# Combine loads turned rows from the edge stage, and takes its second normalisation's sums elsewhere

## The edit

Attend: after VectorE has read the turned rows in PSUM, ScalarE copies them once more, whole (adding one to the rows, the offset that combine added to its stored shifts before), into a new tile, and SyncE stores it to a new table of 512 KB a unit. TensorE's next transposes also wait for that copy.

Combine: the turned rows are loaded from the table. ScalarE no longer normalises the rows, TensorE no longer turns them; ScalarE casts the high part from the loaded tile, and GpSimd takes the residual, ahead of its power in the step. The residual of the turned attention rows goes from GpSimd to VectorE, which reads PSUM, now in two buffers; ScalarE's copy for it is gone. VectorE's add becomes two instructions that also sum their rows; a small instruction makes the negative mean of them. ScalarE squares the rows less their mean, with a sum, and adds the epsilon. The statistics instructions are gone.

```diff
...
                             late.back(1).wait_dma(sp, sc_out)
                         sp.dma_start(edge_tiles(K.score_tab, late), sc[late.s][:]).then_inc(sc_out[late.s], 16)
+                    near = st.back(1)
+                    if near.valid():
+                        near.wait(sp, F_copied, DC)
+                        sp.dma_start(K.turned(near.j), xnF[near.s][:].rearrange("p h c r -> p (h c r)")
+                                     ).then_inc(xT_out[near.s], 16)
                 sweep(sp, NU, 6, 3, body, cycle=6, reach=2)
                 for s in range(2):
+                    sp.wait_ge(xT_out[s], 16 * (NU // 2))
                     sp.wait_ge(vj_out[s], 16 * (NU // 2))
...
                         if not (st.static and st.j == 0):
                             pe.wait_ge(T_low, st.j * DC)
+                            pe.wait_ge(F_copied, st.j * DC)
                         for c in range(DC):
...
                         for c in range(DC):
                             nc.scalar.copy(xnT[st.s].high[:, c, :], psT[c][:]).then_inc(T_high, 1)
+                        st.wait_dma_free(act, xT_out)
+                        for c in range(DC):
+                            dve_read = st.j * DC + c + 1
+                            act.wait_ge(T_low, dve_read)
+                            nc.scalar.activation(xnF[st.s][:, :, c, :], psT[c][:].rearrange("p (h r) -> p h r", h=2),
+                                                 ACT.Identity, bias=K.one[:]).then_inc(F_copied, 1)
                     if st.ahead(1).valid():
...
                 def load(st):
                     slot = st.slot(8)
-                    st.wait_free(sp, S["x1"], slots=8)
+                    st.wait_free(sp, S["Tl"], slots=4)
+                    sp.dma_start(xT[st.slot(4)][:].rearrange("p c r -> p (c r)"),
+                                 K.turned(half_unit(st)).rearrange("p (h f) -> h p f", h=2)[st.s]
+                                 ).then_inc(xT_in[st.slot(4)], 16)
+                    st.wait_free(sp, S["x1"], HT, slots=8)
                     sp.dma_start(xt[slot][:], half_rows(A["x"], st)).then_inc(x_in[slot], 16)
...
 
                 def body(st):
-                    a, b, d = st.back(2), st.back(3), st.back(5)
+                    a, d = st.back(2), st.back(5)
                     if st.static and st.j == 0:
                         gather(st)
                     if st.ahead(1).valid():
                         st.ahead(1).wait_free(pool, S["gs"], HT, slots=8)
                         gather(st.ahead(1))
+                    if st.valid():
+                        st.wait(pool, S["Th"])
+                        nc.gpsimd.tensor_tensor(xnT[st.s].low[:], xT[st.slot(4)][:], xnT[st.s].high[:], ALU.subtract
+                                                ).then_inc(S["Tl"], 1)
                     if d.valid():
...
                         d.wait(pool, S["rs"])
                         nc.gpsimd.tensor_tensor(mb[d.s][:], nm[d.s][:], rs[d.s][:], ALU.mult).then_inc(S["mb"], 1)
-                    if b.valid():
-                        b.wait(pool, S["Nh"])
-                        b.wait_free(pool, S["F"])
-                        nc.gpsimd.tensor_tensor(qnT[b.s].low[:], qnF[b.s][:], qnT[b.s].high[:], ALU.subtract
-                                                ).then_inc(S["Nl"], 1)
                     dif_of = st.back(1)
...
                     e = st.back(8)
                     if d.valid():
-                        d.wait(dve, S["F"])
-                        nc.vector.tensor_tensor(x1[d.slot(4)][:], xt[d.slot(8)][:], psF[:], ALU.add).then_inc(S["x1"], 1)
+                        dve.wait_ge(S["F"], d.j + 1).then_inc(K.dve_waits, 1)
+                        for n in range(HT):
+                            nc.vector.tensor_tensor_reduce(
+                                out=x1[d.slot(4)][:, n, :], in0=xt[d.slot(8)][:, n, :], in1=psF[:, n, :], scale=1.0,
+                                scalar=0.0, op0=ALU.add, op1=ALU.add, accum_out=total[d.s][:, n:n + 1]
+                                ).then_inc(S["x1"], 1)
                     if e.valid():
...
                         nc.vector.scalar_tensor_tensor(out=psQ[a.s][:], in0=ex[a.s][:], scalar=1.0, in1=psQ[a.s][:],
                                                        op0=ALU.min, op1=ALU.max).then_inc(S["phi"], 1)
-                    if st.valid():
-                        st.wait(dve, S["Th"])
-                        nc.vector.tensor_tensor(xnT[st.s].low[:], psT[:], xnT[st.s].high[:], ALU.subtract
-                                                ).then_inc(S["Tl"], 1)
                     if d.valid():
-                        d.wait(dve, S["x1"])
-                        for n in range(HT):
-                            nc.vector.bn_stats(bn[d.s][:, n, :], x1[d.slot(4)][:, n, :]).then_inc(S["bn"], 1)
+                        d.wait(dve, S["x1"], HT)
+                        d.wait_free(dve, S["mb"])
+                        nc.vector.tensor_scalar(nm[d.s][:], total[d.s][:], -1.0 / D, None, ALU.mult).then_inc(S["nm"], 1)
                     if a.valid():
                         a.wait(dve, S["phi"])
                         nc.vector.tensor_tensor(pk[a.s][:], psQ[a.s][:], rowwise(K.ksum[:], [P, HT, D]), ALU.mult
                                                 ).then_inc(S["pk"], 1)
-                    if d.valid():
-                        dve.wait_ge(S["bn"], (d.j + 1) * HT).then_inc(K.dve_waits, 1)
-                        for n in range(HT):
-                            nc.vector.bn_aggr(mv[d.s][:, n, :], bn[d.s][:, n, :]).then_inc(S["mv"], 1)
                     if a.valid():
                         a.wait(dve, S["pk"])
                         nc.vector.tensor_reduce(nrm[a.s][:], pk[a.s][:].rearrange("p t (h d) -> p t h d", h=MH),
                                                 AX_X, ALU.add).then_inc(S["nrm"], 1)
-                    if d.valid():
-                        d.wait(dve, S["mv"], HT)
-                        nc.vector.tensor_scalar(ve[d.s][:], mv[d.s][:, :, 1], EPS, None, ALU.add).then_inc(S["ve"], 1)
-                        nc.vector.tensor_scalar(nm[d.s][:], mv[d.s][:, :, 0], -1.0, None, ALU.mult).then_inc(S["nm"], 1)
                     if a.valid():
...
                                                 .to_broadcast([P, HT, MH, MC]), ALU.mult).then_inc(S["qn"], 1)
                     if b.valid():
+                        b.wait(dve, S["Nh"])
+                        nc.vector.tensor_tensor(qnT[b.s].low[:], psN[b.s][:], qnT[b.s].high[:], ALU.subtract
+                                                ).then_inc(S["Nl"], 1)
                         b.wait(dve, S["Oh"])
                         nc.vector.tensor_tensor(oT[b.s].low[:], psO[:], oT[b.s].high[:], ALU.subtract
                                                 ).then_inc(S["Ol"], 1)
-                shifts = K.stat[:].rearrange("p u (t a) -> p u t a", a=2)[:, :, :, 1]
-                nc.vector.tensor_scalar(shifts, shifts, 1.0, None, ALU.add).then_inc(stat_shifted, 1)
                 sweep(dve, 2 * NU, 8, 8, body, cycle=8)
...
                 def body(st):
                     q, b, f, m, e = st.back(1), st.back(3), st.back(4), st.back(6), st.back(7)
-                    if st.valid():
-                        st.wait(pe, S["xn"], HT)
-                        if not_first(st):
-                            pe.wait_ge(S["Tl"], st.j)
-                        turn(psT, xn[st.s], st).then_inc(S["T"], 1)
                     if q.valid():
...
                     if b.valid():
                         b.wait(pe, S["qn"])
-                        if not_first(b):
-                            pe.wait_ge(S["Nh"], b.j)
-                        turn(psN, qn[b.s], b).then_inc(S["N"], 1)
+                        b.wait_free(pe, S["Nl"])
+                        turn(psN[b.s], qn[b.s], b).then_inc(S["N"], 1)
                         b.wait(pe, S["o"])
...
                         f.wait(pe, S["Ol"])
                         if not_first(f):
-                            pe.wait_ge(S["x1"], f.j)
+                            pe.wait_ge(S["x1"], f.j * HT)
                         bias(psF[:])
...
             @block.scalar
             def _(act):
-                def normalise(st):
-                    st.wait_free(act, S["xn"], HT)
-                    nc.scalar.copy(mr[st.s][:], K.stat_half(st)).then_inc(S["mr"], 1)
-                    st.wait_dma(act, x_in)
-                    st.wait(act, S["mr"])
-                    st.wait_free(act, S["T"])
-                    for n in range(HT):
-                        nc.scalar.activation(xn[st.s][:, n, :], xt[st.slot(8)][:, n, :], ACT.Identity,
-                                             scale=mr[st.s][:, 2 * n:2 * n + 1], bias=mr[st.s][:, 2 * n + 1:2 * n + 2]
-                                             ).then_inc(S["xn"], 1)
-
                 def body(st):
                     a, b, d, m = st.back(1), st.back(3), st.back(5), st.back(6)
```

(48 more changed lines are left out.)

## What the kernel has to compute

```python
xn = layernorm(x)                          # over 256 channels
x1 = x + gnn(xn, edges) + linear_attention(xn[None])[0]
out = x1 + layernorm(x1) @ W_ffn.T + b     # second normalisation
# linear_attention: q = elu(xn @ wq + bq) + 1, likewise k; q @ (k.T v) / (q . sum k); then @ wo + bo
# gnn: softmax over the edges of a node, sum of messages, gate beta against a skip path, then @ W_m2n.T
```

## The kernel as it stood

| | before |
|---|---|
| median of three runs | 3234.9 us (3233.63 to 3238.19) |
| profiled execution, own time | 3237.1 us |
| its span | 3235.1 us |
| VectorE busy, 2200 to 3200 us (combine) | 997.35 us |
| ScalarE busy, same stretch | 869.43 us |
| GpSimd busy, same stretch | 820.59 us |
| TensorE matmul busy, same stretch | 997.98 us |
| ScalarE busy, 600 to 1500 us (attend) | 254.69 us of 900 |
| GpSimd busy, same stretch | 687.07 us of 900 |
| DMA share, attend / combine | 0.66 / 0.41 |

### Its profile

How to read it: one execution, slowest core, us unless ns; L and a number is a source line. 1 busy time by engine, 2 the same in 40 slices (tenths; PEclk the granted TensorE clock), 3 DMA queues, 4 the chain that set the end, 5 groups by cost and what they waited for, 6 DMA issues and landing times. The chain is left out here.

```text
span 3235.1 us, 81192 instructions
## 1 busy us (share of the span) xinstructions
PE 2969.6 (92%) x19862; PEld 2681.7 (83%) x19862; DVE 2935.2 (91%) x8688; ACT 1962.1 (61%) x4144; POOL 2361.2 (73%) x2686
## 2 busy tenths in 40 slices
PE   3999999799999999999738869999999999999999
PEld 2766667798888888888625569999999999999998
DVE  6999999788888888888789969999999999999998
ACT  2767676222222222222237768888888888888886
POOL 3777776677777777777424468888888888888885
PEclk8999999899999999999869989999999999999999
DMA  5777776666666666666338833334444344444442
GB/s 165 258 252 254 255 256 231 209 198 190 190 194 195 190 190 190 193 193 194 102 119 269 270 113 118 118 118 119 119 119 119 119 117 119 118 118 115 119 119 80
DMA packets 331141, 543.83 MB, mean 168 GB/s; under 512 B 85686, under 2 KB 155022, under 8 KB 330962
## 3 DMA queue, kind: packets, MB, share of 16 engines
q1 hardware_dynamic: 272450, 433.96, 40.6%
q0 software_dynamic: 56448, 104.73, 14.1%
q10 hardware_dynamic: 2192, 4.56, 0.4%
HBM read 330.13 MB, written 214.24 MB: 168 GB/s over the span
## 5 line engine op out<-in xcount | busy, mean ns | idle before, releaser
L867 POOL DMA_INDIRECT at_kv<-kv_tab,at_idx x392 | 398.0, 1015 | 120.1 <-issue 119.1
L1595 POOL DMA_INDIRECT cb_ax<-run_tab,cb_last_edge x392 | 385.9, 984 | 136.1 <-issue 114.6
L873 POOL DMA_INDIRECT at_qd<-q_tab,at_idx x392 | 372.7, 951 | 119.5 <-issue 114.6
L1063 ACT ACTIVATE at_ex<-at_z,minus_one 128x512 f32<-128x512 f32 x196 | 141.9, 724 | 432.6 <-DVE at_z L914 432.6
L1033 PE MATMUL at_acc<-at_xn,at_phi 128*128 128x257 f32 x1568 | 371.9, 380 | 0.0
L231 POOL DMA_INDIRECT pos_tab<-pj_number,pj_pos x294 | 291.7, 992 | 81.9 <-issue 50.7
L185 PE MATMUL at_psK<-mixks_high,at_xnT_low 128*128 128x386 f32 x784 | 298.1, 380 | 37.7 <-DVE at_z L914 37.1
L1033 PEld LDWEIGHTS at_acc<-at_xn,at_phi 128*128 128x128 f32 x1568 | 288.5, 190 | 32.7
L1848 ACT ACTIVATE cb_xm<-cb_x,cb_mb,cb_rs 128x256 f32<-128x256 f32 x392 | 214.6, 595 | 142.2 <-POOL cb_mb L1614 142.2
L186 PE MATMUL at_psK<-mixks_low,at_xnT_high 128*128 128x386 f32 x784 | 266.5, 340 | 0.0
L187 PE MATMUL at_psK<-mixks_high,at_xnT_high 128*128 128x386 f32 x784 | 266.1, 339 | 0.0
(11 more groups left out here) (293 smaller groups left out, 10843.6 us busy)
## 6 DMA issues: line engine op xcount, KB each, us to landing
pj_x<-in_x_dram SPq DMA_DIRECT2D x98, 512.0 KB
kv_tab<-pj_pr SPq DMA_DIRECT2D x98, 512.0 KB
at_x<-in_x_dram SPq DMA_DIRECT2D x98, 512.0 KB
cb_x<-in_x_dram SPq DMA_DIRECT2D x196, 256.0 KB, 2.8
out_dram<-cb_y SPq DMA_DIRECT2D x196, 256.0 KB
skip_tab<-at_skip SPq DMA_DIRECT2D x98, 258.0 KB
cb_ax<-skip_tab SPq DMA_DIRECT2D x196, 129.0 KB, 3.0
q_tab<-pj_pr SPq DMA_DIRECT2D x98, 256.0 KB
```

What stands on the lines that cost most here:

```text
L867: nc.gpsimd.indirect_dma_start(out=kv[st.slot(6)][:, n, :], out_offset=None, in_=K.kv_tab[:, :], in_offset=bass.IndirectOffsetOnAxis(ap=id ...
L873: nc.gpsimd.indirect_dma_start(out=qd[st.slot(6)][:, n, :], out_offset=None, in_=K.q_tab[:, :], in_offset=bass.IndirectOffsetOnAxis(ap=idx ...
L1595: nc.gpsimd.indirect_dma_start(out=ax[st.slot(8)][:, n, 0:C], out_offset=None, in_=K.run_tab[:, :], in_offset=bass.IndirectOffsetOnAxis(ap ...
```

## Timing with the edit

Run time went up by 5.7%.

The changed kernel took 3420.77 us (median of four runs, 3418.53 to 3423.45) beside 3236.55 us for the kernel before: ratio 1.0566, 95% interval 1.0553 to 1.0578, 184.2 us slower. Its profiled execution took 3418.53 us, with a span of 3416.8 us.

What follows compares the result with a forecast made beforehand. The prediction took GpSimd's loop through ScalarE to bound combine: 0.7 us more a step, 137 us over 196 steps, plus 5 us in the edge stage, giving 3376 us, range 3325 to 3425.

Steps and rivals of the forecast that it cites:

- the strongest rival: A follow-up run's rival, for combine's step: sums on VectorE, squares on ScalarE, power on GpSimd set it; over 3360 us.
- What bounds: Combine's repeated step: GpSimd, nearly as full as VectorE, which is relieved; about 6.45 us of own work in 6.80.
- The loop: Combine, GpSimd through ScalarE and back to o: about 7.5 us a step, 0.7 over 6.80; 137 us over 196 steps.
- The wait in front of o: Combine, GpSimd's list: only the difference covers ScalarE's 1.72 us, so GpSimd stands about 1.0 us each step.
- The edge stage's copies and stores: Edge stage: extra copies and stores cost 5 us, since ScalarE is mostly idle there.
- VectorE's relief: Combine's step: statistics, aggregation and first residual leave VectorE, second residual and two summing instructions come; 0.8 to 0.9 us less.
- The way to the other side: Combine: ScalarE scales early enough, GpSimd's 6.45 us alone sets the step, 0.35 us less; 3166 us; chance of faster 0.11.

Runs made afterwards that it cites:

- run 108: Not a label: "that run" is the old kernel with GpSimd's residual moved ahead of the power, 3484.73 us; 108 counts VectorE's adds beside the residual.

## Looking back

### Why the prediction was right

The main cause is the place that the change gave to GpSimd's residual. It moved from behind the product mb to ahead of the power, and from then on nothing but the difference covered the time in which ScalarE normalises and scales, 1.72 us before and after. GpSimd's in-order list then stood for 1.08 us a step in front of the sum o. With that one block moved back and all else of the change kept, the kernel took 3279.81 us and not 3420.77: 141 of the 184 us. With ScalarE's two blocks exchanged instead, so that o no longer hung on mb, it took 3285.43 us. With the block moved in the old kernel, and nothing else of the change, that kernel rose from 3241.4 to 3484.73 us; this is weaker evidence, for there VectorE stays full, 894.00 us of 900, with one small add that grew by 1.17 us a step, so the price is not that of the wait in front of o alone. And the strongest rival, the new chain of squares and mean between VectorE and ScalarE, does not bind in the changed kernel: with the squares moved later alone it took 3424.98 us.

- What bounds: the prediction set VectorE's full row aside and took GpSimd's list, 6.45 us of work in a step of 6.80, as the next to bind. That held.
- The loop (GpSimd's list once round, with its wait for ScalarE's answer to mb), put at 6.45 + 1.0 = about 7.5 us a step, measured 7.69. The wait in front of o was sized well, 1.08 us. Left out were 0.17 us in front of dif: the trace names issue for part of it, and before, the residual's 1.29 us stood between mb and dif. 0.19 us more over 196 steps are 37 us, most of the distance between 3376 forecast and 3421 measured; the time lies 4 us inside the upper end of the range.
- The edge stage's copies and stores, put at 5 us, cost 10: its last matmuls start 10.1 us later. No run isolated it. ScalarE's busy time there rose from 254.69 to 355.51 us of 900, and the DMA share from 0.66 to 0.77.
- VectorE's relief was put at 0.8 to 0.9 us a step. By the durations of its instructions, added up, it is 0.86 us, 8.75 before and 7.88 after, as estimated. Its busy time, which counts overlapping instructions once, fell by only 0.42 us: 997.35 us of 147 steps are 6.78, 827.07 us of 130 steps 6.36. It lies off the path, so the time did not feel it.
- The way to the other side, that GpSimd's 6.45 us alone would set the step if o did not wait and the time be 3166 us, did not come, since o waited; and it was wrong as a mechanism. With the residual moved back, and with ScalarE's two blocks exchanged, only 0.32 and 0.29 us a step were left in front of o, and still the step was 6.92 and 6.98 us and the time 3280 and 3285 us. In these traces ScalarE waits 1.40 and 1.46 us a step for VectorE's mean. In the first VectorE in turn waits 0.57 us a step for ScalarE's cast, and the loop of squares, cast, VectorE's residuals and summing add up to the next mean adds up to that step. In the second that loop is as long, but VectorE is also full, 892.29 us of 900, with a small add that lasts 0.74 us. This part is read from the traces and not shown by a time: with the squares moved later on top of each of the two edits, the kernel took 3325 and 3327 us, each with another hold. In the first the trace shows a loop through TensorE's query product, in the second VectorE's mean stretched to 1.65 to 2.00 us in 46 of 125 steps. What the change would be worth with no such hold stays open.

### What to carry to other kernels

When work changes engines, look less at the engine that is relieved than at the place where the work lands and the place that it leaves: in an in-order list an instruction that seems to be cost may be what covers another engine's answer. For each pair of waits that go from an engine to another and back, add up the way round and compare it with the step, and not for the longest round alone: here a second one of 6.9 us lay right behind the one of 7.7 us. A longer step in which every engine is idler pointed to such a round here, and moving one block tested it. An engine that stays full in a longer step wants another look: compare the mean durations of its instructions, for in the old kernel with the residual moved, one of VectorE's had become six times as long.

### What the runs showed of the hardware

A tiny instruction of VectorE can last as long as a big one of GpSimd. The add or multiply of a constant on 128x2 float32 in SBUF took 0.15 to 0.17 us in other steps of the same traces, but 1.39 us beside GpSimd's residual of 128x512 and 1.91 us when a gather's issue and then that residual ran beside it; both times it ended within 0.03 us of GpSimd's instruction. The trace books this as the instruction's own duration and not as idle time, so a table of waits misses it; the group's mean shows it. VectorE's variance add in the kernel before, then in the old kernel with the residual moved ahead of the power, where 156.6 us busy fall on 112 uses, and one of its uses there:

```profile
L1687 DVE TENSOR_SCALAR cb_ve<-cb_mv 128x2 f32<-128x2 f32 x147 | 33.6, 228 | 0.0
...
L1687 DVE TENSOR_SCALAR cb_ve<-cb_mv 128x2 f32<-128x2 f32 x112 | 156.6, 1398 | 0.0
...
2717.33 0.15 DVE L1687 TENSOR_SCALAR cb_ve<-cb_mv 128x2 f32<-128x2 f32 x1
```

In that run 108 of the 112 adds ran beside the residual and took 1.32 to 1.78 us; the other four, with no residual beside them, took 0.15 or 0.16 us. So where a block stands in GpSimd's list also decides which of VectorE's instructions it stretches.

The Trainium skill, page "SBUF — State Buffer", section "Who interferes with whom", says that VectorE and GpSimd share a pair of SBUF ports that one instruction holds to its end, and that a tensor_scalar is among the instructions that can need the pair. The traces agree with it, by the ends that coincide and by the four adds that ran without the residual. That the ports are the cause no run here shows by itself; and in both cases told above VectorE's instruction had begun before the residual, during the gather's issue, and was still held to the residual's end.

In the changed kernel the sums were cheap to read on VectorE, 83 ns each beside 414 ns of summing add, and dearer on ScalarE, where reading an accumulated sum took 188 ns for each 500 ns of squares.
